# Layer 1's experts gather features, activations and probability in one row and scatter the output itself; shorter sorts; the first attention tiles in another order

**Profile.** The page is one execution under the profiler, slowest core; times in us unless marked ns, Lnnn a source line. Parts: engine busy times, 40 slices in busy tenths (PEclk is TensorE's granted clock), DMA queues, the critical chain, the costliest instruction groups (busy, mean ns, idle before and its releaser), DMA issues. The chain is left out here.

```text
span 1874.6 us, 29708 instructions
## 1 busy us (share of the span) xinstructions
PE 1545.3 (82%) x8773; PEld 1313.1 (70%) x8774; DVE 1043.0 (56%) x2351; ACT 824.7 (44%) x2495; POOL 753.0 (40%) x920
## 2 busy tenths in 40 slices
PE   4869689976997988665799999999499679967993
PEld 3747566755776876445699999999366479966882
DVE  6877776678887555577432323232386656342222
ACT  4339368844777667640122323232145166531110
POOL 1477756555666677600233333333000630003551
PEclk9979899988999999965799999999799789988997
DMA  4133522252336633506211111111474322213444
GB/s 149 51 93 106 95 74 86 84 79 68 96 96 176 188 107 105 90 19 211 64 34 36 34 34 35 34 37 34 133 194 125 72 75 79 87 72 115 142 148 166
DMA packets 98111, 174.32 MB, mean 93 GB/s; under 512 B 22595, under 2 KB 67248, under 8 KB 97747
## 3 DMA queue, kind: packets, MB, share of 16 engines
q0 software_dynamic: 37040, 101.47, 20.6%
q1 hardware_dynamic: 59724, 70.30, 11.5%
q10 hardware_dynamic: 1238, 1.23, 0.2%
HBM read 136.87 MB, written 37.91 MB: 93 GB/s over the span
## 5 line engine op out<-in xcount | busy, mean ns | idle before, releaser
L509 POOL DMA_INDIRECT g_rows<-support,g_idx x488 | 468.1, 959 | 242.3 <-issue 124.4
L981 PE MATMUL banks<-g_rows,g_hot 128*128 128x256 f32 x976 | 292.3, 416 | 95.0 <-DVE g_acc L737 52.2
L981 PEld LDWEIGHTS banks<-g_rows,g_hot 128*128 128x128 f32 x976 | 179.8, 204 | 163.1 <-issue 114.9
L737 DVE TENSOR_TENSOR g_acc<-g_acc,banks 128x256 f32 x488 | 204.3, 419 | 136.8 <-PE banks L981 85.5
L1296 ACT ACTIVATE ex_hs<-banks,ex_b 128x128 f32<-128x128 f32 x456 | 123.8, 383 | 324.3 <-PE banks L1220 324.3
L1220 PEld LDWEIGHTS banks<-ex_xt,ex_w 128*128 128x128 f32 x1824 | 214.4, 193 | 4.7 <-issue 0.9
L1220 PE MATMUL banks<-ex_xt,ex_w 128*128 128x128 f32 x1824 | 215.0, 277 | 1.2 <-DVE ex_xt L1309 1.2
L1360 PE MATMUL banks<-ffn_w,ex_hs 128*128 x912 | 206.1, 379 | 0.0
L551 ACT ACTIVATE g_hot<-g_hot,g_recw 128x128 f32<-128x128 f32 x488 | 158.7, 392 | 86.0 <-DVE g_hot L731 85.9
L1360 PEld LDWEIGHTS banks<-ffn_w,ex_hs 128*128 128x128 f32 x912 | 168.9, 190 | 20.6
L937 PE MATMUL banks<-ffn_w 128*128 128x272 f32 (+1 forms) x640 | 162.7, 399 | 20.0 <-ACT ffn_w L561 19.7
(11 more groups left out here) (398 smaller groups left out, 2519.3 us busy)
## 6 DMA issues: line engine op xcount, KB each, us to landing
ffn_w<-in_f_w SPq DMA_DIRECT2D x16, 1024.0 KB, 11.9
hidden<-ar_ht SPq DMA_DIRECT2D x25, 512.0 KB, 2.6
f_wd<-in_f_wd SPq DMA_DIRECT2D x8, 1024.0 KB, 7.5
g_rows<-support,g_idx POOLq DMA_INDIRECT x488, 2.8
cp_y<-results SPq DMA_DIRECT2D x10, 512.0 KB, 6.7
graph<-cp_gr SPq DMA_DIRECT2D x25, 130.0 KB, 2.4
support<-g_td SPq DMA_DIRECT2D x25, 128.0 KB, 1.7
normed<-rt_xs SPq DMA_DIRECT2D x25, 128.0 KB, 1.7
```

Of the source, the lines that this page charges most:

```text
L509: pool.indirect_dma_start(out=rows[j % RING][:, :], out_offset=None, in_=d.support, in_offset=bass.IndirectOffsetOnAxis(ap=idx[:, j:j + 1] ...
L737: dve.tensor_tensor(a, a, out_bank[j % 6].unsqueeze(1), ALU.add).then_inc(s_add, 1)
L981: pe.matmul(out_bank[j % 6], hot[j // EB % 3][:, j % EB, :], rows[j % RING][:, :], start=True, stop=True).then_inc(s_sum, 1)
```

**Starting point.**

| what | before |
|---|---|
| time, median of 3 runs (lowest to highest) | 1880.01 us (1878.31 to 1882.28) |
| the profiled execution's own time, its span | 1876.29 us, 1874.6 us |
| TensorE, VectorE, ScalarE, GpSimd busy | 82%, 56%, 44%, 40% |
| mean granted TensorE clock | 0.909 of full |
| layer 1's key-value sums end (last value write of VectorE) | 1455.6 us into the span |
| first matmul of the gates in `phase_attend_route` | 1504.32 us |
| last score of the gates | 1669.94 us |
| first gather of `phase_experts1` issued | 1695.47 us |
| one block of `phase_experts1`, steady (from one block's transposes to the next's) | 4.33 us |
| last expert result of VectorE begins | 1842.83 us |
| DMA rate in the last four fortieths of the span | 115, 142, 148 and 166 GB/s |

**Computes.**

```python
def _L1_mix_ref(seq, wq, wk, wv, wo, bo, ln_k_g, ln_k_b, ln_v_g, ln_v_b):
    q = _split_heads(seq @ wq.T, B, S)
    k = _split_heads(seq @ wk.T, B, S)
    v = _split_heads(seq @ wv.T, B, S)
    k = _layer_norm(k, ln_k_g, ln_k_b)
    v = _layer_norm(v, ln_v_g, ln_v_b)
    kv = jnp.einsum('bhsd,bhse->bhde', k, v) / S
    ga = jnp.einsum('bhsd,bhde->bhse', q, kv)
    ga = ga.transpose(0, 2, 1, 3).reshape(B, S, EMBED)
    return ga @ wo.T + bo

def _L1_ffn_ref(x, W1, b1, Wg, bg, Wd, bd):
    xf = x.reshape(-1, orig_shape[-1])
    H = jax.nn.gelu(xf @ W1 + b1, approximate=False)
    probs = jax.nn.softmax((H @ Wg + bg) / TEMP, axis=-1)
    assign = jnp.argmax(probs, axis=-1)
    out = jnp.zeros_like(xf)
    for e in range(Wd.shape[0]):
        y = H @ Wd[e] + bd[e]
        sel = (assign == e)[:, None]
        out = out + jnp.where(sel, probs[:, e:e + 1] * y, 0.0)
    return out.reshape(orig_shape)

xn = _layernorm(x, axis=-1)
x = x + _L1_gnn_ref(xn, ...) + _L1_mix_ref(xn[None], ...)[0]
x = x + _L1_ffn_ref(_layernorm(x, axis=-1)[None], ...)[0]
return x
```

**Patch.**

`hidden1` in DRAM gets rows of 1281 numbers: 1024 features, the 256 of `x`, and the probability. The features and `x` are stored tile by tile; the probabilities of tiles 0 to 19 are worked out and stored in the middle of the phase, those of tiles 20 to 24 after the last tile. The experts gather this row (five buffers, where there were three), take the index columns as they lie, and VectorE adds the bias and then, with one more operation, multiplies by the probability and adds `x`; the result is scattered to the output. `phase_combine` and the `results1` tensor are gone. The sort's helpers do per-bucket operations with one wide operation, hold index values in bf16, use three one-hot buffers in place of two without a hardware loop, and find the blocks' owners while TensorE finishes. In attention the fold of keys and values takes fewer operations with masks and products prepared in the phase before, the graph term of tiles 0 and 1 comes ahead of the mixing products, `gelu(0)` comes ahead of `root(1)` on ScalarE, and the order of work within a tile is another.

```diff
-    link(dve.tensor_scalar(base, base, float(P), -1.0, ALU.mult, ALU.add))
-    link(dve.tensor_tensor(base, base, before, ALU.subtract))
-    link(dve.tensor_tensor(base, base, psum[:, 0:buckets], ALU.add))
-    for b in range(buckets):
-        ins = dve.scalar_tensor_tensor(out=cn[:, b, :], in0=cn[:, b, :], scalar=base[:, b:b + 1],
-                                       in1=oh[:, b, :], op0=ALU.add, op1=ALU.mult)
-    link(ins)
+    link(dve.scalar_tensor_tensor(out=base, in0=base, scalar=float(P), in1=late, op0=ALU.mult, op1=ALU.subtract))
+    link(dve.tensor_tensor(cn, cn, base.unsqueeze(2).to_broadcast([P, buckets, cols]), ALU.add))
+    link(dve.tensor_tensor(cn, cn, oh, ALU.mult))
...
 def sort_owner(dve, m, link, end, tmp, owner, buckets, nblk):
 
-    link(dve.memset(tmp, 0.0))
-    for b in range(buckets - 1):
-        link(dve.scalar_tensor_tensor(out=tmp, in0=m.iota[:, 0:nblk], scalar=end[:, b:b + 1], in1=tmp,
-                                      op0=ALU.is_ge, op1=ALU.add))
-    link(dve.tensor_copy(owner, tmp))
-
-
-def invert_vector(dve, m, link, pos, value, work, whole, hi_hot, lo_hot, psum, cols, nblk, s_hot, s_placed):
-
-
-
-    lo, hi, ids, none = (work[:, i, :] for i in range(4))
-    lo, hi, ids, none = lo[:, 0:cols], hi[:, 0:cols], ids[:, 0:nblk], none[:, 0:nblk]
+    past_end = tmp[:, 0:nblk * (buckets - 1)].rearrange("p (j b) -> p j b", j=nblk)
+    link(dve.tensor_tensor(past_end, m.iota[:, 0:nblk].unsqueeze(2).to_broadcast([P, nblk, buckets - 1]),
+                           end[:, 0:buckets - 1].unsqueeze(1).to_broadcast([P, nblk, buckets - 1]), ALU.is_ge))
+    link(dve.tensor_reduce(m.scratch_owner[:, 0:nblk], past_end, AX.X, ALU.add))
+    link(dve.tensor_copy(owner, m.scratch_owner[:, 0:nblk]))
...
+def invert_vector(dve, m, link, pos, value, work, whole, half, hi_hot, lo_hot, psum, cols, nblk, several, s_hot, s_placed, owners):
...
+    iota, lo, hi, tile = half[:, 0:P], half[:, P:P + cols], half[:, P + cols:P + 2 * cols], half[:, P + 2 * cols:P + 3 * cols]
...
-    def step(g, s, k, last):
-        dve.wait_ge(s_placed, freed(g))
-        dve.tensor_tensor(lo_hot[s][:, :, :], m.iota[:, 0:P].unsqueeze(1).to_broadcast([P, PICK, P]),
-                          lo[:, bass.ds(g * PICK, PICK)].unsqueeze(2).to_broadcast([P, PICK, P]), ALU.is_equal).then_inc(s_hot, 1)
-    tiles(dve, step, cols // PICK)
-    dve.wait_ge(s_placed, done(cols // PICK - 1))
+    for g in range(cols // PICK):
+        past(dve, s_placed, g - slots + 1)
+        dve.tensor_tensor(lo_hot[g % slots], iota.unsqueeze(1).to_broadcast([P, PICK, P]),
+                          lo[:, g * PICK:(g + 1) * PICK].unsqueeze(2).to_broadcast([P, PICK, P]), ALU.is_equal).then_inc(s_hot, 1)
+    owners()
+    dve.wait_ge(s_placed, cols // PICK)
...
+            def fetch(j):
+                pool.indirect_dma_start(out=hin[j % DEEP][:, :], out_offset=None, in_=d.hidden1,
+                                        in_offset=bass.IndirectOffsetOnAxis(ap=m.token[:, j:j + 1], axis=0)).then_inc(s_load[j % DEEP], 16)
+
             for j in range(DEEP):
                 fetch(j)
             for j in range(nblk):
+                pool.wait_ge(s_out, j + 1)
                 if j + DEEP < nblk:
-                    pool.wait_ge(s_turned, j + 1)
                     fetch(j + DEEP)
-                pool.wait_ge(s_out, j + 1)
-                send(j)
-            for s in range(SLOTS):
-                pool.wait_ge(s_store[s], 16 * ((nblk - s + 1) // 2))
+                pool.indirect_dma_start(out=d.out, out_offset=bass.IndirectOffsetOnAxis(ap=m.dest[:, j:j + 1], axis=0), in_=ys[j % OUTS][:, :],
+                                        in_offset=None, bounds_check=N - 1, oob_is_err=False).then_inc(s_store[j % OUTS], 16)
...
-                past(dve, s_store[j % 2], 16 * (j // 2))
-                dve.tensor_tensor(ys[j % 2][:, :].unsqueeze(1), yp[j % 2][:, 0:C].unsqueeze(1), m.b2[:, bass.ds(e, 1), :], ALU.add).then_inc(s_out, 1)
+                past(dve, s_store[j % OUTS], 16 * (j // OUTS))
+                y, row_x, row_p = ys[j % OUTS][:, :], hin[j % DEEP][:, HID:HID + C], hin[j % DEEP][:, HID + C:HID + C + 1]
+                dve.tensor_tensor(y.unsqueeze(1), yp[j % 2][:, 0:C].unsqueeze(1), m.b2[:, bass.ds(e, 1), :], ALU.add).then_inc(s_biased, 1)
+                dve.wait_ge(s_biased, j + 1)
+                dve.scalar_tensor_tensor(out=y, in0=y, scalar=row_p, in1=row_x, op0=ALU.mult, op1=ALU.add).then_inc(s_out, 1)
...
-                sp.dma_start(d.hidden1[t * P:(t + 1) * P, :], ht[t % 2][:, :, :].rearrange("p q c -> p (q c)")).then_inc(s_kept[t % 2], 16)
+                sp.dma_start(d.hidden1[t * P:(t + 1) * P, 0:HID], ht[t % 2][:, :, :].rearrange("p q c -> p (q c)")).then_inc(s_kept[t % 2], 16)
+                sp.dma_start(d.hidden1[t * P:(t + 1) * P, HID:HID + C], m.x[:, t, :]).then_inc(s_rows, 16)
+                if t == BEST:
+                    sp.wait_ge(s_prob, 1)
+                    sp.dma_start(chance[:, 0:BEST, :], m.prob[:, 0:BEST, :]).then_inc(s_rows, 16)
+            sp.wait_ge(s_prob, 2)
+            sp.dma_start(chance[:, BEST:T, :], m.prob[:, BEST:T, :]).then_inc(s_rows, 16)
...
             exponent(0)
             root(0)
             norm(0)
             norm(1)
             exponent(1)
-            root(1)
             act.wait_ge(m.s_hidden, 64)
             gelu(0)
+            root(1)
...
+            value_sum = acc[:, 0:2 * KW].rearrange("p (h c) -> p h c", h=CH)[:, :, P]
+            key_sum = acc[:, 0:2 * KW].rearrange("p (h c) -> p h c", h=CH)[:, :, P + 1]
+            link(dve.tensor_scalar(cols[:, 0:CH], value_sum, m.p_col[:, 0:1], None, ALU.mult))
             for h in range(CH):
...
+                ins = dve.scalar_tensor_tensor(out=bd[:, h, :], in0=acc[:, h * KW:h * KW + P], scalar=m.p_col[:, 0:1], in1=m.p_key[:, 0, :], op0=ALU.mult, op1=ALU.mult)
             link(ins)
...
+                ins = dve.scalar_tensor_tensor(out=bd[:, h, :], in0=m.p_key[:, 1, :], scalar=cols[:, h:h + 1], in1=bd[:, h, :], op0=ALU.mult, op1=ALU.add)
             ins.then_inc(s_block, 1)
...
+            link(dve.scalar_tensor_tensor(out=cols[:, CH:2 * CH], in0=key_sum, scalar=m.p_col[:, 2:3], in1=m.p_col[:, 3:4].to_broadcast([P, CH]), op0=ALU.mult, op1=ALU.add))
+            dve.wait_ge(s_spread, 1)
+            link(dve.tensor_copy(r_[:, :, :].rearrange("p h c -> p (h c)"), m.psum[0][:, :]))
...
-            link(offset(0, 5))
             dve.wait_ge(s_r, 1)
             for h in range(CH):
-                ins = dve.tensor_copy(r_[:, h, :], m.psum[4 + h][:, 0:C])
+                ins = dve.scalar_tensor_tensor(out=r_[:, h, :], in0=r_[:, h, :], scalar=cols[:, CH + h:CH + h + 1],
+                                               in1=m.psum[4 + h][:, 0:C], op0=ALU.mult, op1=ALU.add)
             ins.then_inc(s_rheld, 1)
+            link(offset(0, 5))
...
+            logits(0)
+            alphas(0)
+            for t in range(2):
+                attend(t)
+            for t in range(2):
                 link(mixed(t))
+                ins = measure(t)
+            link(ins)
+            moments(0)
+            for t in range(2, 6):
+                ins = mixed(t)
+            link(ins)
             dve.tensor_copy(turned[:, 2, 2, P:P + X], bg[:, :]).then_inc(s_yadd, 6)
-            for g in range(2):
-                logits(g)
-                alphas(g)
-                for t in range(span(g).start, span(g).stop):
-                    ins = attend(t)
-                link(ins)
-                moments(g)
-                moments_end(g)
-                if g == 0:
-                    turn(0)
-                    turn(1)
-                    for t in range(6, LEAD):
-                        ins = mixed(t)
-                    ins.then_inc(s_yadd, LEAD - 6)
-                    dve.wait_ge(s_yadd, LEAD)
-                    link(offset(5, 5))
+            moments_end(0)
+            logits(1)
+            turn(0)
+            turn(1)
+            for t in range(6, LEAD):
+                ins = mixed(t)
+            ins.then_inc(s_yadd, LEAD - 6)
+            dve.wait_ge(s_yadd, LEAD)
+            alphas(1)
+            for t in range(span(1).start, span(1).stop):
+                attend(t)
+                ins = measure(t)
+            link(ins)
+            moments(1)
+            moments_end(1)
+            link(offset(5, 5))
             for t in range(T):
                 for what, i in at.get(t - 1, []):
                     if what == "moments":
                         moments_end(i)
                 if t > 0:
+                    keep(t - 1)
+                    if t + 2 < T:
+                        turn(t + 2)
+                    if t + LEAD < T:
+                        mixed(t + LEAD).then_inc(s_yadd, 1)
                     scores(t - 1)
...
             for t in range(T):
                 if t == 0:
                     pe.wait_ge(s_yadd, LEAD)
-                if t + 1 < T:
```

(101 more changed lines are left out.)

122 lines of the change are left out of this document (50 added, 72 removed).

**Forecast.** Where the change acts, VectorE chains and DMA were taken to set the end, except TensorE-paced expert blocks. Savings 23 + 1 + 17 + 6 + 5 - 2 = 50 us gave 1880 - 50 = 1830 us, between 1818 and 1845.

**After the run.** New time over old: 0.9696, so faster.

| what | before | after |
|---|---|---|
| time, median (lowest to highest) | 1881.14 us (1878.31 to 1882.77) | 1824.70 us (1820.21 to 1825.40) |
| ratio to the kernel before | | 0.9696, 95% interval 0.9676 to 0.9717 |
| the profiled execution's own time, its span | 1876.29 us, 1874.6 us | 1824.47 us, 1822.6 us |
| TensorE, VectorE, ScalarE, GpSimd busy | 82%, 56%, 44%, 40% | 85%, 57%, 45%, 41% |
| mean granted TensorE clock | 0.909 | 0.914 |

A forecast was written before the change was run, and what follows sets the result against it.

The forecast's parts named there:

- The end: After layer 1's last scatter: output scattered directly, starting about 0.6 us earlier and followed by some 7.4 us; 23 us saved.
- The blocks: Experts' blocks: stay at TensorE's 4.33 us each; gathers grow by a quarter, and the DMA engines have room.
- The rival: Experts' gathers: unaligned 5,124-byte rows make DMA pace blocks at 6.2 us, kernel 1890 us; slower at all given 0.03.
- the sum: Whole kernel: 23 + 1 + 17 + 6 + 5 - 2 = 50 us saved.
- The first gather without an index copy: Start of layer 1's experts: the first gather needs no index copy, 1 us saved.
- Attention: Attention's start: shorter fold, early graph term and new order take most of three TensorE waits and VectorE's queue; 17 us.
- the queue that follows: Attention's first tiles: VectorE's queue after the three waits, mostly removed too, counted inside the 17 us.
- The fold: Attention's start: TensorE waited 5.88 us for it; a shorter fold helps take most of the waits, inside the 17 us.
- Layer 1's sort and choice of experts: Before layer 1's experts: sort 5 us by fewer gaps, hidden owners, fused operations; choice on 5 tiles, not 25, 1 us.
- The hope that bf16 inputs would run faster: Layer 1's sort: bf16 inputs perhaps faster, counted within the sort's 5 us.
- Layer 0's sort: Layer 0's sort, twice as wide as layer 1's: 5 us saved.
- The single-number stores of probabilities: Middle of the phase: 2,560 single numbers in one transfer could hold up the feature stores, costing 2 us.

**Why the prediction was right, and what in it was off.**

The main cause of the measured 56 us is two chains that had stood bare on the path to the end. The combine phase at the end of layer 1 is gone: from the last expert result to the end the trace has 9.5 us where it had 31.8, and with the old end alone put back the kernel took 1843.0 us, 24 us more by ratio. And attention feeds TensorE sooner: from the key-value sums to the last gate score ("the stretch" below) it takes 191.1 us where it took 214.8; with the old order of work alone put back the stretch took 212.6 us, and the kernel 18 us more by ratio. The sorts give the rest: in the trace 4.7 us in layer 0 and 6.9 us in layer 1 together with the choice of experts. Of these less reaches the end: the kernel before with the new sorts alone was 5.5 us faster by ratio (2.6 to 8.1).

- The end, forecast at 23 us: traced 22.3 us, with a size that was right by luck. The forecast was that the last scatter would start 0.6 us sooner and be followed by the 7.4 us that had followed the old last store. It starts 1.75 us after the last expert result begins, where the old scatter started 1.53 us after it. And the 7.8 us behind it have nothing of that store: the scatter lands in 2.1 us, and then GpSimd executes a drain, which the timeline leaves out, of 5.28 us (1817.13 to 1822.41). The kernel before has the same two pieces between its last scatter and the first read of the combine phase: a drain of 5.28 us from 1846.70, and 7.87 us from the scatter's start at 1844.36 to the read at 1852.23. Behind its last store, in turn, DMA still moved data until 0.7 us before the end. So what went away is all that stood from that first read on, 22.3 us; the drain stays.
- The blocks, forecast to stay at TensorE's 4.33 us: they do, with rows of 5,124 bytes in place of 4,096. The rival, that such rows would gather slowly enough to pace the experts and give 1890 us, did not come about: a gather's landing went from 4.4 to 4.8 us (medians), a steady block takes 4.33 us in both, and with five buffers it is issued blocks ahead; the DMA engines are 52% busy in the steady blocks against 43%. The Trainium skill, in "DMA: Bandwidth & Descriptors", section "How a descriptor splits into AXI transactions", has it that a descriptor whose start is not aligned to 256 bytes fetches bytes that it doesn't use. No run here separates that from the rows' greater length; the landing grew by 0.4 us in all.
- The first block, not in the sum: first gather to last result grew by 1.4 us. The first 16 expert matmuls took 5.64 us in place of 3.62, at a granted clock of 0.63 in place of 1.00.
- The first gather without an index copy, forecast at 1 us: from the sort's last operation of VectorE to the first gather it takes 1.16 us where it took 1.51. This term was over-sized: it is 0.35 us.
- Attention, forecast at 17 us: traced 23.7 us. This is the step that was mis-sized, and the mechanism was partly another than the sum named. It counted three waits of TensorE at the first tiles: 5.88 us for the fold, 5.40 us for the first normalised tile, 6.76 us for gelu(0). The third is hardly a term: with gelu(0) behind the second group's root again, TensorE waited 5.69 us for it, but then 2.15 us in place of 7.00 for VectorE, and the stretch grew by 1.5 us with no difference in the kernel's time that is clear of noise. What was left out, but for a word on the queue that follows, was the order inside each tile: VectorE turned the next tile only after its graph-term work, and TensorE waited 2.92, 0.91 and 2.18 us for it and then ran slowly. With that order alone put back the stretch was 10.4 us longer and the kernel 8 us slower by ratio. So without it some 13 us would be left of the 23.7, where the sum had 17: that the forecast was not too high is luck.
- The fold, inside that term: with the old fold alone put back the stretch was 5.2 us longer; the kernel's time was 4.5 us longer by ratio, within the noise. In the old order the new fold took 2.2 us off the stretch, in an execution whose mixing products ran 2.3 us slower by a lower clock, so the two sizes may not differ.
- Layer 1's sort and choice of experts, forecast at 6 us: 6.9 us with the gather's 0.35, about as said. The choice alone is 1.3 us of it: with the new sorts alone in the kernel before, 5.2 us were saved here. The hope that bf16 inputs would run faster failed: a one-hot write of 640 columns takes 0.82 us with f32 and with bf16 inputs, and one of 2,850 takes 3.13 us with both. The gain came from closed gaps and fewer operations. The Trainium skill, in "VectorE: DVE Perf Modes", section "What auto-detection actually checks", asks for 16 bits and a step of one element in every tensor for the packed mode of a two-input operation; here one input repeats an element along each row, and the unchanged times agree.
- Layer 0's sort, forecast at 5 us: 4.7 us. In the profiled execution of the changed kernel the part from layer 0's last expert result to the key-value sums then took 4.4 us longer. In the kernel before with the new sorts alone it took 128.5 us against 128.1, and in four variants of the changed kernel that keep its loads and work there 126.8 to 128.1 us, so the change does not force that loss; why this execution had it is open.
- The single-number stores of probabilities, forecast to cost 2 us: around them TensorE's gates follow each other at 5.65 us as before (1622.44, 1628.09, 1633.74), and with these stores and those of `x` left out and the old end in place the stretch took 190.96 us against 191.11, so nothing.

The size came out because errors went both ways. Against the sum of 50 us the trace has 52.0: 6.7 us more in attention and 2 us for stores that cost nothing, less the 4.4 us ahead of the key-value sums, 1.4 us at the first block, and about 1.7 us in the end, the first gather and layer 0's sort. By the medians the gain was 56 us.

**What to carry to other kernels.**

When a wait is to be taken away, look for the one that stands behind it: two engines that wait for each other's work at the start of a pipeline give only the longer of the two, and here 5.7 us of wait came back for 1.5 us of time. In a loop whose slowest engine is fed by another, let the feeding engine do that piece first and its own work after; that reordering alone, with no operation removed, was worth 8 us. To forecast what will stand behind a last instruction, read it behind an instruction of the same kind: here the trace of the kernel before showed 7.87 us between the last scatter and the next phase's first read, while the forecast took the 7.4 us behind a store. A phase that only reads back, scales, adds and stores rows can go into the producer if what it needs travels in the same gathered row.

**What the runs showed of the hardware.**

A wait can cost more than its length, by TensorE's clock behind it. In the changed kernel with the old order inside a tile, the 32 matmuls of a tile's hidden features took 5.46 us behind a wait of 2.95 us, at a mean granted clock of 0.69 (partly at 1.2, partly at 2.4 GHz), and 3.84 us behind a wait of 0.91 us, at 1.00.

But the same work does not always meet the same clock. These are stretches of TensorE's mixing products, by the view of windows (length, busy time of each engine, then the granted clock, the DMA share and rate), in the kernel before, the kernel after and the kernel after with the old fold of keys and values:

```profile
1472.00:1482.00 10.00, 8.90 (x40) 7.52 (x40) 5.40 (x19) 1.49 (x2) 7.56 (x9) 1.00 0.30 55
```

```profile
1466.00:1477.00 11.00, 10.97 (x42) 9.10 (x42) 8.48 (x33) 3.80 (x6) 8.36 (x9) 0.82 0.32 56
```

```profile
1465.00:1476.00 11.00, 9.28 (x41) 7.52 (x40) 9.30 (x35) 2.11 (x4) 8.26 (x10) 0.99 0.31 56
```

The same 40 matmuls take 8.90 us at the full clock (2.4 GHz) and 10.83 us where part of the stretch was granted the half one (1.2 GHz). The work ahead of them was denser in the changed kernel (TensorE busy 6.6 of the 10 us from 1456 on, against 6.9 of the 15 us from 1457 on), and yet the clock was lower. With the changed fold and the same work ahead, they took 8.90 us in the variant that has the old end back and in the one that has only `root(1)` ahead of `gelu(0)` again. So the moment at which the clock rises differs between executions of the same work. At the experts' start the first 16 matmuls took 3.62 us before, and 4.44 to 5.73 us in the changed kernel and the six variants, which all reach them after a shorter sort. The Trainium skill, in "TensorE: Matmul & The Clock Gate", section "What's actually happening", says that the default is the throttled state, that recent activity of the array lifts it, and that the point of transition varies from run to run; the spread seen here agrees.

GpSimd's drain of 5.28 us stands at the end of layer 1's experts in every trace of this case, behind the landing of the last scatter. In the kernel before and in the variants with the old end the combine phase starts only behind it; in the others the span ends there.
